# Shorter reciprocal roots, earlier row statistics, and a norm chain one step earlier in a linear-attention and mixture-of-experts kernel

**Profile.** How to read it: one execution, slowest core, us unless ns; L and a number is a source line. 1 busy time by engine, 2 the same in 40 slices (tenths; PEclk the granted TensorE clock), 3 DMA queues, 4 the chain that set the end, 5 groups by cost and what they waited for, 6 DMA issues and landing times.

```text
span 551.4 us, 8869 instructions
## 1 busy us (share of the span) xinstructions
PE 447.4 (81%) x2189; PEld 260.6 (47%) x2190; DVE 316.7 (57%) x624; ACT 233.7 (42%) x527; POOL 290.6 (53%) x221
## 2 busy tenths in 40 slices
PE   2875984425678797898799989999999999999665
PEld 2331431012323452463364657767767767777422
DVE  5677676998799799951954723333333333333107
ACT  3533765001421331123444426555555555656403
POOL 4017685415788788887000006666666656666600
PEclk9987998557797998999799989999999999999968
DMA  8742786977353454419919445766776766664595
GB/s 240 227 146 89 229 306 224 360 277 237 120 180 117 160 170 147 138 73 295 360 46 271 115 155 89 113 106 102 115 109 112 116 101 107 109 108 50 59 285 190
DMA packets 73417, 90.30 MB, mean 164 GB/s; under 512 B 7752, under 2 KB 56488, under 8 KB 73384
## 3 DMA queue, kind: packets, MB, share of 16 engines
q1 hardware_dynamic: 53848, 66.05, 38.5%
q0 software_dynamic: 14448, 19.34, 21.0%
q10 hardware_dynamic: 5088, 4.50, 2.5%
HBM read 50.66 MB, written 39.21 MB: 163 GB/s over the span
## 4 chain that ended last, share of the span: by engine, by line
PE 48%; DVE 21%; DMA 12%; issue 9%; POOL 4%; ACT 4%; another core or an unknown queue 1%; POOLq 0%; DVEq 0%; ACTq 0%; SPq 0%
PE mm_ps L327 29%; DMA y_scratch<-y,X 10%; PE sum_ps L327 8%; DVE st L1035 5%; DVE kv L1027 4%; PE sum_ps L1341 2%; PE turn_ps L1363 2%; POOL qs L574 2%; PE mm_ps L1470 2%; PE mm_ps L1509 1%; DVE h_mlp L1172 1%; PE turn_ps L1509 1%; PE turn_ps L1440 1%; ACT on L821 1%
## 5 line engine op out<-in xcount | busy, mean ns | idle before, releaser
L642 POOL DMA_INDIRECT y_scratch<-y,X x79 | 123.0, 1557 | 139.8 <-ACT y L877 100.0
L327 PE MATMUL mm_ps<-w_gu,xT 128*128 x474 | 104.0, 356 | 1.6 <-DVEq L1253 1.6
L574 POOL TENSOR_TENSOR qs<-st,q_sb 128x1024 f32<-128x1024 f32 x32 | 75.5, 2358 | 37.6 <-DVE st L1035 30.2
L1163 DVE TENSOR_TENSOR xT<-turn_ps,xT 128x256 f16<-128x256 f32 x79 | 33.4, 424 | 86.0 <-ACT xT L788 73.5
L327 PE MATMUL sum_ps<-wd,hT 112*128 x316 | 81.3, 380 | 0.0
L1035 DVE TENSOR_TENSOR_SCAN st<-sum_ps,kv 128x512 f32<-128x512 f32 x64 | 75.2, 1211 | 3.2 <-POOL qs L574 2.1
L327 PE MATMUL mm_ps<-an2T,w 128*128 128x512 f16 x264 | 66.0, 405 | 12.6 <-DVE h_mlp L1172 5.4
L1341 PE MATMUL sum_ps<-qs,sumk 128*32 128x512 f32 x128 | 39.2, 695 | 45.0 <-POOL qs L574 44.9
L608 POOL DMA_INDIRECT rows_scratch<-rows,slot_u x64 | 62.6, 979 | 17.5 <-issue 15.7
L327 PEld LDWEIGHTS mm_ps<-w_gu,xT 128*128 128x128 f16 x474 | 46.3, 98 | 33.2 <-issue 3.6
L1258 DVE SCALAR_TENSOR_TENSOR h<-mm_ps,X,sl 128x224 f32<-128x224 f32 x79 | 35.6, 450 | 41.8 <-ACT sl L861 40.0
(11 more groups left out here) (176 smaller groups left out, 534.4 us busy)
## 6 DMA issues: line engine op xcount, KB each, us to landing
vrep<-v_scratch SPq DMA_DIRECT2D x64, 256.0 KB
rows_scratch<-zrow SPq DMA_DIRECT2D x20, 548.0 KB, 7.5
X<-rows_scratch SPq DMA_DIRECT2D x80, 137.0 KB, 2.6
w_gu<-y_scratch SPq DMA_DIRECT2D x16, 256.0 KB, 4.7
y_scratch<-zrow ACTq DMA_DIRECT2D x6, 640.0 KB, 7.2
w_gu<-in_L_ffn_gate_proj_dram SPq DMA_DIRECT2D x16, 224.0 KB, 5.5
w_gu<-in_L_ffn_up_proj_dram SPq DMA_DIRECT2D x16, 224.0 KB, 6.2
wd<-in_L_ffn_down_proj_dram SPq DMA_DIRECT2D x1, 3136.0 KB, 16.7
```

Of the source, the lines that this page charges most:

```text
L327: last = nc.tensor.matmul(out_ap, lhsT, rhs, start=(n == 0), stop=(n == len(pairs) - 1))
L574: nc.gpsimd.tensor_tensor(qs[:, u % 2, :, :], st[:, u % 2, :, :], pair_bc(q_sb[:, TOK(a)]), ALU.mult).then_inc(s["qs_ready"], 1)
L642: nc.gpsimd.indirect_dma_start(y_dram[u % 2], bass.IndirectOffsetOnAxis(ap=X[:, u, TOKEN_C:TOKEN_C + 1].bitcast(U32), axis=0), y[:, u, :], ...
L1163: nc.vector.tensor_tensor(xT[:, u % 2, 1, :, :].rearrange("p c n -> p (c n)"), PS[u % 2][:, 0:KC * P], xT[:, u % 2, 0, :, :].rearrange("p ...
```

**Starting point.**

| | us |
|---|---|
| median of three runs | 555.08 |
| the profiled execution, its own time / its span | 553.57 / 551.4 |
| busy over the span: TensorE / VectorE / ScalarE / GpSimd | 447.4 / 316.7 / 233.7 / 290.6 |
| busy in 0 to 30: TensorE / VectorE / GpSimd | 16.31 / 16.71 / 9.55 |
| busy in 90 to 140 (iteration 1): TensorE / VectorE / GpSimd | 17.77 / 46.91 / 17.73 |
| busy in 190 to 240 (iteration 3): TensorE / VectorE / GpSimd | 42.55 / 45.83 / 43.26 |
| busy in 300 to 500 (mostly experts): TensorE / VectorE / GpSimd | 195.75 / 74.31 / 105.72 |

**Computes.**

```python
xn = layernorm(x)                                  # x: (4, 512, 256) f32: 4 batches
# gated linear attention, 16 heads, key dim 8, value dim 16
a = rmsnorm(xn, ln1_w)
q, k, v, g = a @ Wq, a @ Wk * 0.25, a @ Wv, a @ Wg + bg
gk = log_sigmoid(a @ Wkg1 @ Wkg2 + bkg2) / 16
# S[t] = S[t-1] * exp(gk[t]) + k[t] v[t]^T ;  o[t] = q[t] . S[t]     (512 steps)
o = (o - mean(o)) * rsqrt(var(o) + 1e-5)           # per head
y = xn + (silu(g) * o) @ Wo
m = rmsnorm(y, ln2_w)
s = y + (silu(m @ W1) * (m @ W3)) @ W2             # MLP, hidden 704
# mixture of experts on xn: 16 experts of width 224, the 4 best of each token
w = top4_normalised(softmax(xn @ router_w.T + expert_bias))
ffn = sum over 4 of w * (silu(xn @ gate_e) * (xn @ up_e)) @ down_e
out = x + s * silu(ffn)
```

**Modification.** A reciprocal root takes 8 VectorE operations: the seed is made from -v/2 in one, then a step of higher order and a Newton step with scaled constants. Before it took 11: two for the seed, three Newton steps of three. In the prologue the statistics of batches 1 to 3 stand before the logits are taken out, and GpSimd makes the rows of batch 1 before the first decay sum. The norm chain runs its parts one step earlier and ends at u = 6; the MLP of the same batch begins at u = 7, so the MLP of `c` has its parts m = 0 in the iteration before and m = 1 to 7 in u = 0 to 6. The last iteration has 7 steps. GpSimd's holds stand at u = 2 and u = 5, and the numbers of scatters per step follow. The expert weights are split by a running step number.

```diff
-        def rsqrt_seed(step, r, v, magic=RSQRT_MAGIC):
-            step(nc.vector.tensor_scalar(r.bitcast(I32), v.bitcast(I32), 1, None, ALU.logical_shift_right))
-            nc_i = nc.vector.tensor_scalar(r.bitcast(I32), r.bitcast(I32), -1.0, float(magic), ALU.mult, ALU.add)
-        def rsqrt_newton_neg(step, r, neg_half_v, t):
-            for n in range(NEWTON):
-                step(nc.vector.tensor_tensor(t, r, r, ALU.mult))
-                step(nc.vector.tensor_tensor(t, t, neg_half_v, ALU.mult))
-                ins = nc.vector.scalar_tensor_tensor(out=r, in0=t, scalar=1.5, in1=r, op0=ALU.add, op1=ALU.mult)
...
+        def rsqrt_of_neg_half(step, r, neg_half_v, t):
+            step(nc.vector.tensor_scalar(r.bitcast(I32), neg_half_v.bitcast(I32), -0.5, float(SEED_OF_NEG_HALF), ALU.mult, ALU.add))
+            step(nc.vector.tensor_tensor(t, r, r, ALU.mult))
+            step(nc.vector.tensor_tensor(t, t, neg_half_v, ALU.mult))
+            step(nc.vector.scalar_tensor_tensor(out=t, in0=t, scalar=5.0 / 3.0, in1=t, op0=ALU.add, op1=ALU.mult))
+            step(nc.vector.scalar_tensor_tensor(out=r, in0=t, scalar=1.25, in1=r, op0=ALU.add, op1=ALU.mult))
+            step(nc.vector.tensor_tensor(t, r, r, ALU.mult))
+            step(nc.vector.scalar_tensor_tensor(out=t, in0=t, scalar=3.375, in1=neg_half_v, op0=ALU.mult, op1=ALU.mult))
+            return nc.vector.scalar_tensor_tensor(out=r, in0=t, scalar=2.25, in1=r, op0=ALU.add, op1=ALU.mult)
...
-        SCATTERS = (2, 3, 4, 2, 3, 4, 3, 3)
+        SCATTERS = (1, 4, 3, 3, 4, 3, 3, 3)
...
+        MLP_FROM = U - 1
         def turns(eng, step_fn):
             for it in range(1, B + 2):
-                for u in range(U):
-                    step_fn(batch(it), batch(it - 1), batch(it - 2), u)
+                for u in range(U if it <= B else MLP_FROM):
+                    c, m = (it - 1, u - MLP_FROM) if u >= MLP_FROM else (it - 2, u + U - MLP_FROM)
+                    step_fn(batch(it), batch(it - 1), batch(c), m, u, (it - B) * U + u)
...
-        def experts_at(c, u):
+        def experts_at(n):
+            if n <= E - 4:
+                return (n - 1,) if n >= 1 else ()
+            return (2 * n - E + 2, 2 * n - E + 3)
...  GpSimd, prologue
-            decay_sum(0)
             pool.wait_ge(s["ln_ready"], 2)
             for t in range(TPB, 2 * TPB):
                 normed_rows(t)
+            decay_sum(0)
...  GpSimd, recurrence of the later batches
-                    if b and u == 3:
+                    if b and u == 2:
                         pool.wait_ge(s["head_dve"], (b + 1) * HEAD_STEPS)
-                    if u == 6:
+                    if u == 5:
                         pool.wait_ge(s["row_rstd"], b + 1)
...  VectorE, prologue
+            statistics(1)
+            scales(TPB, 2 * TPB, 3 * TPB)
             dh_low(GC, 3 * KC + 1)
             row_scales(0, TPB)
+            statistics(2)
+            statistics(3)
             take_out(0, LG_OUT)
...
-            statistics(1)
-            scales(TPB, 2 * TPB, 3 * TPB)
-            low_rows(1)
+            row_scales(TPB, 2 * TPB)
...
-                for _ in recurrence(0, u):
-                    pass
+                rec = recurrence(0, u)
                 if u == 0:
-                    row_scales(TPB, 2 * TPB)
-                    statistics(2)
-                    statistics(3)
-                if u == 1:
+                    for _ in range(2):
+                        next(rec)
+                    low_rows(1)
                     scales(2 * TPB, NT, 6 * TPB)
                     row_scales(2 * TPB, NT)
+                for _ in rec:
+                    pass
...  the norm chain, VectorE (ScalarE and TensorE likewise one step earlier)
-                    if u == 2:
+                    if u == 1:
                         chain = sem_chain(dve, s["head_dve"], 0, HEAD_STEPS, b)
...
-                    if u == 6:
+                    if u == 5:
                         chain = sem_chain(dve, s["row_dve"], 0, ROOT_STEPS, b)
...  TensorE
-                if c is not None and u < NF:
-                    gate_up_mlp(c, u)
+                if c is not None and m < NF:
+                    gate_up_mlp(c, m)
```

More of the change, by code:

```diff
@@ L16 @@
 EPS = 1e-5
-RSQRT_MAGIC = 0x5F3759DF
-NEG_HALF_MAGIC = RSQRT_MAGIC - 0x400000 + 0x40000000
-NEWTON = 3
+SEED_OF_NEG_HALF = 0x5F3759DF - 0x400000 - 0x40000000
+ROOT_STEPS = 8
 def sem_chain(eng, sem, base, per=0, it=0, between=None):
@@ L261, in build_block @@
         vt_out = [s["vt_out0"], s["vt_out1"]]
-        def rsqrt_seed(step, r, v, magic=RSQRT_MAGIC):
-            step(nc.vector.tensor_scalar(r.bitcast(I32), v.bitcast(I32), 1, None, ALU.logical_shift_right))
-            nc_i = nc.vector.tensor_scalar(r.bitcast(I32), r.bitcast(I32), -1.0, float(magic), ALU.mult, ALU.add)
-            return nc_i
-        def rsqrt_newton_neg(step, r, neg_half_v, t):
-            for n in range(NEWTON):
-                step(nc.vector.tensor_tensor(t, r, r, ALU.mult))
-                step(nc.vector.tensor_tensor(t, t, neg_half_v, ALU.mult))
-                ins = nc.vector.scalar_tensor_tensor(out=r, in0=t, scalar=1.5, in1=r, op0=ALU.add, op1=ALU.mult)
-                if n < NEWTON - 1:
-                    step(ins)
-            return ins
+        def rsqrt_of_neg_half(step, r, neg_half_v, t):
[7 more added lines that the diff above has]
+            return nc.vector.scalar_tensor_tensor(out=r, in0=t, scalar=2.25, in1=r, op0=ALU.add, op1=ALU.mult)
         xq = [s[f"x_in{c}"] for c in range(B)]
@@ L333, in build_block @@
         SCATTER_FROM = 5
-        HEAD_STEPS = 4 + 3 * NEWTON
-        SCATTERS = (2, 3, 4, 2, 3, 4, 3, 3)
+        HEAD_STEPS = 2 + ROOT_STEPS
+        SCATTERS = (1, 4, 3, 3, 4, 3, 3, 3)
         FIRST_SCATTERS = (2, 1, 3)
@@ L381, in build_block @@
         xback = [xback_f[:, c * TPP:(c + 1) * TPP, :].rearrange("p t d -> p (t d)") for c in range(PIECES)]
-        def experts_at(c, u):
[L385 to L388, removed]
+        def experts_at(n):
+            if n <= E - 4:
+                return (n - 1,) if n >= 1 else ()
+            return (2 * n - E + 2, 2 * n - E + 3)
+        assert experts_at(U + MLP_FROM - 1)[-1] == E - 1
         block = ctx.enter_context(nc.Block())
@@ L587, in _ @@
             pool.wait_ge(s["evac_act"], ACT_NTH[Q_OUT])
-            pool.wait_ge(s["w13_in"], 64)
-            pool.wait_ge(s["late_in"], 32)
             for u in range(U):
-                for p, i in outs_at(u):
-                    if i == Z_OUT:
-                        decay_sum(p)
                 product(0, u)
@@ L599, in _ @@
                         normed_rows(t)
-                else:
+                for p, i in outs_at(u):
+                    if i == Z_OUT:
+                        decay_sum(p)
+                if u == 2:
+                    pool.wait_ge(s["w13_in"], 64)
+                    pool.wait_ge(s["late_in"], 32)
+                if u >= 2:
                     mlp_weights((u - 2) // 3, (u - 2) % 3)
@@ L610, in scatter, with step_fn @@
                         rows[:, t, :], None).then_inc(s["scatter"], 16)
-            def step_fn(a, b, c, u):
+            def step_fn(a, b, c, m, u, n):
                 if a is not None:
@@ L725, in take_out @@
                     nc.scalar.activation(K_BANK, bank_of(p, i), ACT.Copy).then_inc(s["evac_act"], 1)
-                    act.sem_inc(s["k_bank"], 1)
                 if i == K_OUT and p > 0:
@@ L794, in gate_silu, with step_fn @@
                 nc.scalar.activation(sg[HP[m], m % 2, :], M[2 * m % NBANK][0:FT[m][1], :], ACT.Silu).then_inc(s["sg_ready"], 1)
-            def step_fn(a, b, c, u):
+            def step_fn(a, b, c, m, u, n):
                 if b == 0:
-                    half, n = u % (U // 2), -(-(NT + 1) // (U // 2))
-                    zero(y_dram[u // (U // 2)][half * n * P:min((half + 1) * n, NT + 1) * P], "y_zero")
-                if c is not None and u < NF:
-                    gate_silu(c, u)
+                    half, k = u % (U // 2), -(-(NT + 1) // (U // 2))
+                    zero(y_dram[u // (U // 2)][half * k * P:min((half + 1) * k, NT + 1) * P], "y_zero")
+                if c is not None and m < NF:
+                    gate_silu(c, m)
                 if b is not None:
@@ L822, in step_fn @@
                                                  accum_out=grow[3][:, t:t + 1]).then_inc(s["ms_ready"], 1)
-                    if u == 7:
+                    if u == 6:
                         act.wait_ge(s["row_rstd"], b + 1)
@@ L831, in step_fn @@
                     next_banks(a)
-                if b is not None and u == 7:
+                if b is not None and u == 6:
                     for i in range(KC):
@@ L839, in step_fn @@
                     value_half(a, int(u == 7))
-                if c == B - 1 and u == U - 1:
+                if c == B - 1 and m == U - 1:
                     rows_high(0, 0)
                     rows_high(0, 1)
```

(52 more changed lines are left out.)

**After the run.** Change in run time: -2.6%.

The changed kernel takes 540.85 us (median of 10 runs, 538.77 to 544.65) against 555.44 us before (10 runs, 553.34 to 558.89): a ratio of 0.974 (95% interval 0.971 to 0.9771), 14.6 us less. The profiled execution has a span of 539.9 us, where that of before had 551.4.

What follows compares the result with a forecast made beforehand. The prediction took VectorE as the fullest engine in iterations 1 to 3, its norm chains in order between the scans. Savings of 5 + 2.5 + 2.7, about 10 us, gave 545 us, range 538 to 552.

Steps and rivals of the forecast that it cites:

- the prologue: Before the recurrence: earlier statistics let TensorE turn and project batch 1 3 to 5 us sooner, partly taken back; 2.5 us.
- the shift of the norm chain: End of iteration 3: first MLP part moves into the recurrence's last step, leaving iteration 4; about 2.7 us saved.
- the roots: Head and row chains of iterations 1 to 4, one prologue root: nine times 0.4 to 0.65 us, about 5 us.
- The rival: VectorE at u = 1 waits for squares; MLP at u = 0 delays transposes 2.7 us in four iterations: 558 us; slower 0.07.

Runs made afterwards that it cites:

- VectorE's part alone: The new prologue with GpSimd's old order in batch 0's recurrence, on the kernel before: 550.89 us against 558.44, ratio 0.9875.

**Why the prediction was right, and where its sum was not.**

The direction and the range were right: 545 us (538 to 552) was forecast, 540.85 measured. The saving was forecast as 10 us and is 14.6, and two of the three terms were mis-sized, in opposite directions: taken alone, the prologue gave 7.2 us more than its term, the shift of the norm chain 3.6 us less, the roots 1.0 us more. That the sum missed by 4.6 us and not by more is in part luck.

- **Main cause: the prologue.** The new order of the prologue, put alone into the kernel before, gave a ratio of 0.9826 (0.9764 to 0.9889), some 9.7 us, and batch 1's first scan 12.0 us earlier (76.72 us instead of 88.68). The prediction gave it 2.5 us. It followed batch 1 only: its statistics, its rows, a start on TensorE 3 to 5 us sooner with part of that taken back. For batch 1 the size was met but not the way: that part alone gave 2.4 us (0.8 to 4.1), while TensorE turned batch 1's rows 1.3 us sooner, and what came 4.6 us sooner was batch 0's first scan, which had stood behind batch 1's statistics.

  What the prediction left out stands in the same change: in batch 0's recurrence GpSimd no longer does the decay sums of batches 1 to 3 ahead of the products of their steps (the excerpt of the diff does not show this), and the row scales of batches 2 and 3 are made inside the first step, not behind the second. GpSimd's order alone moved batch 1's first scan by 4.3 us, VectorE's part alone by 3.9 us, both by 12.0 us. The order spares TensorE a wait of 2.13 us for a product near the end of batch 0's recurrence. Early scales bring batch 2's low halves 3.9 us sooner, 47.27 us instead of 51.17. With both, GpSimd is idle when the scales are ready: batch 2's rows came at 38.60 us instead of 47.77, its low halves at 43.66. That both are worth more than their sum rests on these landmarks; by the times alone they are worth 3.7 and 7.0 us, together 9.7, each with an interval of 2 to 4 us to either side. The forecast rested on VectorE's timeline and has no term for GpSimd's, where 10.72 us of waiting stood ahead of a decay sum and the product right behind it.

- **The roots: right.** Each root loses three operations, in the head norm of 0.195 to 0.226 us; nine of the eleven roots were counted, at some 5 us; the shorter roots alone gave 0.9893 (0.9838 to 0.9947), some 6.0 us. That the chains count nearly in full fits what stands around them: in the head chains of the recurrence VectorE goes from one operation to the next without a wait, with the scans behind it and GpSimd's product held until the chain is through. What a product beside the chain costs shows at the operation ahead of the root: 0.19 us in iteration 4, it took 1.45 us in iteration 1 of the changed kernel, ending where GpSimd's product ended (104.53 + 2.34 = 106.87 us against 105.47 + 1.45 = 106.92 us). This operation with and without a GpSimd product beside it:

```profile
105.47 1.45 DVE L1205 TENSOR_SCALAR ghead<-ghead 128x64 f32<-128x64 f32 x1
...
245.59 0.19 DVE L1205 TENSOR_SCALAR ghead<-ghead 128x64 f32<-128x64 f32 x1
```

GpSimd's product at the same time:

```profile
104.53 2.34 POOL L573 TENSOR_TENSOR qs<-st,q_sb 128x1024 f32<-128x1024 f32 x1 [7.57 <-DVE st L1037]
```

  The Trainium skill, page "SBUF — State Buffer", section "SBUF: two separate sides", says that GpSimd and VectorE, in certain of its operations, take a shared pair of ports as an exclusive lock, and that the other one blocks for the whole instruction; these rows agree with it.

- **The shift of the norm chain: wrong, nothing instead of 2.7 us.** The step that failed is that a part of the MLP leaves iteration 4 at no cost to the recurrence. The shift alone gave 1.0017 (0.9986 to 1.0048), and the changed kernel without the shift 0.9708 (0.9656 to 0.976), no slower than with it. Without the shift, batch 1's first scan to the last scan takes 149.9 us and the last scan to the last MLP 54.5; with it, 156.4 and 49.2. The gain at the end is there, and larger than forecast, 5.3 us (0.9 us of it a shorter unexplained wait); the 6.5 us ahead of it eat it. Of these, 2.9 us are one wait: at u = 7 VectorE's first gating product needs ScalarE's silu, which needs TensorE's first MLP part, which stands behind a W2 step of 5.77 us. Moving that product behind the next scans turned the wait into one of 2.8 us for the K bank, because ScalarE copies that bank behind the same silu. With both moved, iteration 2 took 47.8 us instead of 50.8 and the ratio was 0.9641 (0.9585 to 0.9696), clear of the change's 0.971 to 0.9771. From batch 3's first scan to the last then took longer, 45.1 us against 42.8 with the product alone moved, so the rest of the cost is not one wait; where it sits is open.

- **The rival.** The slower way that was named, at 558 us, had the MLP part delaying the transposes and VectorE waiting for squares. The delay is there in one iteration and not in the next: the transposes began 4.5 us behind batch 2's first scan, 1.5 us behind it without the shift, but 2.4 us behind batch 3's, 6.3 us without. It did not hold VectorE, whose sums of squares began without a wait in iterations 1 to 3 of the changed kernel (104.24, 147.14 and 198.73 us) and after 1.66 us in iteration 4. The shift did cost time in the iterations, 2.9 us of it through the silu at u = 7, about as much as it gave back at the end: the shift alone came out 0.9 us slower, and its interval reaches from 0.8 us faster to 2.7 us slower.

**What to carry to other kernels.**

When work is moved out of a prologue's waits, follow it on every engine that takes part: here, at the next batch's start, an early result was worth 3.9 us, an early consumer 4.3 us, and both 12.0 us. A lead at one landmark is not yet time saved: 9.7 us of those 12.0 were measured. Before work is pulled into a loop's last step, ask what stands behind it in each engine's order; a wait that is moved on one engine comes back on the next one if the value that is late stays late. And compare kernels by landmarks inside the trace where their totals scatter more than the question allows, with the scatter of the landmark itself, about 1 us here, kept in mind.

**What was not expected of the hardware.**

In iteration 4 ScalarE or VectorE stands still for 7 to 12.5 us in all eleven traces, and no releaser is shown. In the changed kernel, ScalarE:

```profile
256.70 0.60 ACT L793 ACTIVATE sg<-mm_ps 128x512 f32<-128x512 f32 x1 [10.19 <-remote]
```

With the roots alone it was VectorE:

```profile
264.07 0.69 DVE L1166 TENSOR_TENSOR h_mlp<-mm_ps,sg 128x512 f32<-128x512 f32 x1 [12.48 <-remote]
```

At this time the loads of the expert weights run: from 250 to 255 us of the changed kernel the DMA moved 384 GB/s, and the one instruction packet of that stretch fell into it (queue, kind: packets, MB, share of 16 engines):

```profile
q1 hardware_dynamic: 1627, 1.37, 79.7%
q0 software_dynamic: 184, 0.53, 26.3%
q8 instruction: 1, 0.02, 1.2%
```

The Trainium skill, page "Runtime: NRT & Kernel Launch", section "Instruction fetch mechanics", says that an engine's instruction memory is refilled in blocks of 16 KiB through a DMA queue, and that this is mostly hidden; the packet of 0.02 MB would fit such a block. But in the kernel before, where ScalarE waits from 257.52 to 264.65 us, no instruction packet falls into the wait; the nearest ones lie at 245.9 and 271.5 us. So the packet does not go with the wait in every trace. What the wait is was not tested and stays open.
